# Mixer: turns and exponents as TensorE products with a step table

**Trace summary.** How to read it: one execution, slowest core, us unless ns; L and a number is a source line. 1 busy time by engine, 2 the same in 40 slices (tenths; PEclk the granted TensorE clock), 3 DMA queues, 4 the chain that set the end, 5 groups by cost and what they waited for, 6 DMA issues and landing times.

```text
span 348.7 us, 7729 instructions; the slowest of 8 cores (345.3 to 349.0 us)
## 1 busy us (share of the span) xinstructions
PE 277.2 (79%) x2432; PEld 258.0 (74%) x2432; DVE 255.8 (73%) x559; ACT 236.4 (68%) x600; POOL 55.9 (16%) x84
## 2 busy tenths in 40 slices
PE   0104122579899999998899989997999999999794
PEld 0103122478888999988899989997999999998684
DVE  3989979856777766663666657789986767779943
ACT  0899998346587788864666533998779788589300
POOL 2300000070013333310111000203334331000000
PEclk9999999999999999999999999999899999999989
DMA  4990000006539999991477720324699997333101
GB/s 117 285 234 10 0 0 2 5 13 172 150 123 230 259 264 266 247 269 41 140 218 211 208 73 2 64 59 64 123 208 219 226 206 140 94 108 122 69 0 62
DMA packets 18296, 46.23 MB, mean 133 GB/s; under 512 B 2000, under 2 KB 3152, under 8 KB 18256
## 3 DMA queue, kind: packets, MB, share of 16 engines
q0 software_dynamic: 10080, 19.93, 28.7%
q1 hardware_dynamic: 8176, 25.81, 23.3%
HBM read 45.20 MB, written 0.53 MB: 131 GB/s over the span
## 4 chain that ended last, share of the span: by engine, by line
PE 56%; ACT 20%; DVE 11%; issue 8%; DMA 3%; DVEq 0%; POOL 0%; ACTq 0%; POOLq 0%
PE psum L94 35%; PE psum L1182 10%; ACT e_v L1262 5%; ACT m_angle L516 4%; ACT m_z L526 4%; PE psum L1201 3%; DMA w_high<-weights 2%; PE psum L567 2%; DVE e_v L1352 2%; PE psum L961 1%; DVE e_v L1357 1%; PE psum L604 1%; PE psum L1146 1%; DVE w_low L206 1%; DVE m_z L322 1%
## 5 line engine op out<-in xcount | busy, mean ns | idle before, releaser
L1262 ACT ACTIVATE e_v<-e_second,e_first 128x128 f32<-128x128 f32 x224 | 69.1, 396 | 0.0
L1352 DVE SCALAR_TENSOR_TENSOR e_v<-e_v,e_tau 128x512 f32<-128x512 f32 x64 | 47.0, 752 | 14.5 <-ACT e_v L1262 14.1
L1182 PE MATMUL psum<-e_w,w_raw 128*128 128x258 f32 x224 | 54.9, 389 | 0.0
L94 PE MATMUL psum<-x_high,w_high 128*128 128x258 f32 x176 | 50.7, 288 | 1.1 <-DVE w_low L206 1.1
L247 POOL DMA_DIRECT2D d_low<-down_rows x32 | 28.1, 879 | 137.7 <-ACT d_low L241 137.7
L94 PE MATMUL psum<-x_low,w_high 128*128 128x258 f32 x176 | 49.8, 283 | 0.0
L94 PE MATMUL psum<-x_high,w_low 128*128 128x258 f32 x176 | 49.5, 281 | 0.0
L206 DVE TENSOR_TENSOR w_low<-w_raw,w_high 128x1024 fp32r<-128x1024 f32 x31 | 37.9, 1225 | 13.4 <-ACT w_high L201 13.4
L1182 PEld LDWEIGHTS psum<-e_w,w_raw 128*128 128x128 f32 x224 | 41.2, 194 | 4.9
L201 ACT CAST w_high<-w_raw 128x1024 fp32r<-128x1024 f32 x31 | 32.5, 1052 | 13.6 <-PE psum L94 9.2
L94 PE MATMUL psum<-x_high,d_high 128*128 128x258 f32 x128 | 40.3, 315 | 0.0
(11 more groups left out here) (230 smaller groups left out, 673.3 us busy)
## 6 DMA issues: line engine op xcount, KB each, us to landing
w_raw<-weights SPq DMA_DIRECT2D x47, 512.0 KB, 5.5
d_high<-down_rows POOLq DMA_DIRECT2D x32, 256.0 KB, 6.8
d_low<-down_rows POOLq DMA_DIRECT2D x32, 256.0 KB, 6.4
w_high<-weights POOLq DMA_DIRECT2D x3, 512.0 KB, 6.7
w_low<-weights POOLq DMA_DIRECT2D x3, 512.0 KB, 11.8
out<-tokens SPq DMA_DIRECT2D x4, 129.0 KB, 2.9
m_inputs<-mix SPq DMA_DIRECT2D x1, 259.0 KB, 3.1
e_keys<-keys SPq DMA_DIRECT2D x2, 128.0 KB, 4.7
```

What stands on the lines that cost most here:

```text
L94: last = pe.matmul(out, w, v, start=start and n == 1, stop=stop and n == 3 * len(terms))
L1182: last = pe.matmul(o, stream.raw(u, part, f), self.WF[:, c % self.WS], start=start, stop=stop)
L1262: made = act.activation(self.V[:, i % self.VS, h, r], self.S2[:, y * KH + h], ACT.Identity, bias=self.S1[:, y * KH + h, rg * self.RG + r:r ...
L1352: dve.scalar_tensor_tensor(a, a, self.TAU[:, y * KH + h:y * KH + h + 1], a, ALU.is_ge, ALU.mult).then_inc(self.kept, 1)
```

**Starting point.**

| | us |
|---|---|
| median of 3 runs (lowest, highest) | 349.39 (348.89, 349.87) |
| the profiled execution's own time | 351.36 |
| span of its slowest core (core 6) | 349.0 |
| spans of all cores | 345.3 to 349.0 |
| PE, DVE, ACT busy over the span | 277.2, 255.8, 236.4 |

**Reference program.**

```
dt = jnp.exp(log_dt)                       # 256 channels
Cc = C[..., 0] + 1j * C[..., 1]            # 256 channels x 64 states
w = -jnp.exp(log_w_real) + 1j * w_imag
dtA = w * dt[:, None]
K = dtA[:, :, None] * jnp.arange(L)        # L = 512
Cm = Cc * (jnp.exp(dtA) - 1.0) / w
K = jnp.einsum('chn,hnl->chl', Cm, jnp.exp(K))
h = 2 * K.real                             # 256 x 512
h = concat(cls_tok, h)
h = h + attention(layernorm(h))            # 16 heads of 128
h = h + experts(layernorm(h))              # 4 heads, top 8 of 128 x 128 keys, 4096 experts
```

**Change tried.**

- Each angle and each exponent is now a product on TensorE: the 64 channels of a group stand on the partitions of the weights (`m_turn_parts`, `m_decay_parts`, a high and a low part of the value in FP32R), and the moving side is a table `m_steps` (128 x 64 x 32, 1 MB) that holds step `b` at each channel's own row. A batch is 32 channels x 32 steps in two PSUM banks. Rounding is done in the same accumulation: constants of 1.5 * 2^23 are added and subtracted over all rows (`m_step_rows`), and the negated turns are then added. That is 10 matmuls of 512 columns for a batch of turns and 2 for one of exponents, 8 batches of each, on a ring of three pairs of banks.
- ScalarE reads each batch from PSUM with one sine, or one exponential, of 128 x 1024. It also copies out all of `m_u`; the vector engine keeps no angle and no rounding work. It makes the low parts, and leaves the last additions of the last doubling to TensorE, which transposes both terms into the same PSUM bank.
- 20 matmuls of the identity run on TensorE ahead of the first product.
- The three early weight negations of the scalar engine move from the start to between the first sines. Two more loads stand at the head of the GpSimd queue.

```diff
+    TURN_BANKS = (6, 7)
+    GROWN = 6
+    LAST = LEVELS - 1
+    WARM = 20
...
+        self.STEPS = sb("m_steps", [P, CHGRP, SPAN], F32R)
+        self.ROWS = sb("m_step_rows", [P, STEP_ROWS * P + 1], F32R)
+        self.TURN = sb("m_turn_parts", [P, 2, 2, 2, P], F32R)
+        self.DECAY = sb("m_decay_parts", [P, 2, 2, P], F32R)
...
+    def of_batch(self, t, m):
+
+        return t[:, m * self.HALVES:(m + 1) * self.HALVES].rearrange("p h b -> p (h b)")
+
+    def pair(self, n):
+
+        b = 2 * (n % self.PAIRS)
+        return self.core.PS[:, b:b + 2].rearrange("p b n -> p (b n)")
...
+        pool.dma_start(self.STEPS[:, :, :], self.steps).then_inc(self.steps_in, 16)
+        pool.dma_start(self.ROWS[:, :], self.step_rows).then_inc(self.rows_in, 16)
...
+    def both(self, t, rows):
+
+        return wide(t[rows].rearrange("p (g n) -> p g n", g=2)[:, :, :, None], [P // 2, 2, NST, 2])
+
+    def part(self, t, rows, j):
+
+        return t[rows, :, j].rearrange("p g (n r) -> p g n r", r=2)
+
+    def highs(self, act, t, source, done):
+        for j in range(2):
+            own = slice(j * CHGRP, (j + 1) * CHGRP)
+            last = act.copy(self.part(t, own, j), self.both(source, own))
+        last.then_inc(done, 1)
+
+    def lows(self, dve, t, source, highs, done):
+        dve.wait_ge(highs, 1)
+        for j in range(2):
+            own, other = slice(j * CHGRP, (j + 1) * CHGRP), slice((1 - j) * CHGRP, (2 - j) * CHGRP)
+            last = dve.tensor_tensor(self.part(t, other, j), self.both(source, own), self.part(t, own, j).bitcast(F32), ALU.subtract)
+        last.then_inc(done, 1)
+
     def multiply(self, dve, g):
 
         z = self.of_group(self.Z, g)
-        dve.wait_ge(self.decays, 1)
-        dve.wait_ge(self.rotations, g + 1)
-        dve.tensor_tensor(z, z, self.of_group(self.A, g), ALU.mult).then_inc(self.powers, 1)
+        dve.wait_ge(self.rotations, 2 * g + 2)
+        dve.wait_ge(self.decays, 2 * g + 2)
...
         dve.wait_ge(self.args, 3)
         quarter = step(dve.tensor_scalar(ANG[:, self.COS], ANG[:, self.ONE], 0.25, None, ALU.add))
+        self.lows(dve, self.TURN[:, 0], ANG[:, self.ONE], self.turn_highs, self.turn_lows)
...
+        self.lows(dve, self.DECAY, self.DR, self.decay_highs, self.decay_lows)
         dve.wait_ge(self.exps, 1)
...
+        link(dve.tensor_scalar(Q1, self.PI[:, self.LAST], -1.0, None, ALU.mult))
...
+            if k == self.LAST:
+                dve.tensor_tensor(self.X[:, 0, :, :, :, 0], wr, pr, ALU.mult)
+                dve.tensor_tensor(self.X[:, 1, :, :, :, 0], wi, pi, ALU.mult)
+                dve.tensor_tensor(self.X[:, 0, :, :, :, 1], wi, pr, ALU.mult)
+                dve.tensor_tensor(self.X[:, 1, :, :, :, 1], wr, wide(as_g(Q1)[:, :, None, :], s), ALU.mult).then_inc(self.levels, 1)
+                return
...
-        def angle_steps(steps):
-
-            dve.wait_ge(self.turned, 1)
-            for b in steps:
-                last = dve.tensor_scalar(self.A[:, :, b], core.PS[:, 1, 0:NCH], float(b), core.QUARTER, ALU.mult, ALU.add)
-            last.then_inc(self.dve_angles, 1)
-
-        def reduce_turns(g):
-
-            a, r = self.of_group(self.A, g), self.K[:, :, :].rearrange("p h b -> p (h b)")
-            if g:
-                dve.wait_ge(self.reduced, g)
-            else:
-                dve.wait_ge(self.dve_angles, 1)
-                dve.wait_ge(self.angles, 1)
-            dve.tensor_scalar(r, a, ROUND, None, ALU.add).then_inc(self.rounded, 1)
-            dve.wait_ge(self.rounded, g + 1)
-            dve.scalar_tensor_tensor(a, r, ROUND, a, ALU.subtract, ALU.subtract).then_inc(self.reduced, 1)
-
-        double(0)
-        angle_steps(range(self.DVE_STEPS))
-        double(1), double(2), double(3)
-        reduce_turns(0), reduce_turns(1)
-        for n in range(4, 8):
-            self.turned_in(dve, dve.tensor_copy, n, self.u_dve)
-        reduce_turns(2), reduce_turns(3)
+        for k in range(LEVELS):
+            double(k)
...
     def scalar(self, act, stream):
         core = self.core
         PS = core.PS
-        as_g = lambda ap: wide(ap.rearrange("p (g n) -> p g n", g=2)[:, :, :, None], [P, 2, NST, 2])
-        for u in range(stream.WHOLE, stream.READY):
-            stream.early_negative(act, u)
+
+        def turn_in(ns):
+            for n in ns:
+                g, a0 = n % 2, 4 * (n // 2)
+                act.wait_ge(self.u_turned, n + 1)
+                act.copy(self.U[:, g * P:(g + 1) * P, a0:a0 + 4],
+                         PS[:, self.TURN_BANKS[n % 2]].rearrange("p (a h) -> p h a", a=4)).then_inc(self.u_in, 1)
+
+        def rotations(batches):
+            for m in batches:
+                act.wait_ge(self.turns, m + 1)
+                act.activation(self.of_batch(self.R, m), self.pair(m), ACT.Sin, bias=core.QUARTER, scale=-TWO_PI).then_inc(self.rotations, 1)
+
+        def decays(batches):
+            for m in batches:
+                act.wait_ge(self.exponents, m + 1)
+                act.activation(self.of_batch(self.Z, m), self.pair(self.BATCHES + m), ACT.Exp).then_inc(self.decays, 1)
+
+        act.wait_ge(core.const_loaded, 16)
+        act.activation(self.FIRST[:, :], core.QUARTER, ACT.Tanh)
         act.wait_ge(self.args, 2)
-        act.copy(self.DUP[:, 2:4], as_g(self.DR[:, :]))
+        self.highs(act, self.DECAY, self.DR, self.decay_highs)
+        act.wait_ge(self.args, 3)
+        self.highs(act, self.TURN[:, 0], self.ANG[:, self.ONE], self.turn_highs)
         act.activation(self.TH[:, :], self.DR[:, :], ACT.Tanh, scale=0.5)
         act.activation(self.E0[:, :], self.DR[:, :], ACT.Exp).then_inc(self.exps, 1)
-        act.wait_ge(self.args, 3)
-        act.copy(self.DUP[:, 0:2], as_g(self.ANG[:, self.ONE])).then_inc(self.dup, 1)
+        act.wait_ge(self.turn_lows, 1)
+        act.activation(self.TURN[:, 1], self.TURN[:, 0].bitcast(F32), ACT.Copy, scale=-1.0).then_inc(self.turn_negated, 1)
         for k in range(LEVELS):
             act.activation(self.ER[:, k], self.DR[:, :], ACT.Exp, scale=float(SPAN << k))
         act.wait_ge(self.turns_in, 1)
         first = slice(0, self.POW)
         act.activation(self.SN[:, first], self.ANG[:, first], ACT.Sin, scale=TWO_PI).then_inc(self.sins, 1)
-        act.wait_ge(self.turned, 1)
-
-        def angles(steps):
-            for b in steps:
-                last = act.activation(self.A[:, :, b], PS[:, 0, 0:NCH], ACT.Identity, bias=core.QUARTER, scale=float(b))
-            return last
-
-        angles(range(self.DVE_STEPS, self.DVE_STEPS + 2))
         act.wait_ge(self.turns_in, 2)
         act.activation(self.SN[:, self.POW:], self.ANG[:, self.POW:], ACT.Sin, scale=TWO_PI).then_inc(self.sins, 1)
-        angles(range(self.DVE_STEPS + 2, SPAN)).then_inc(self.angles, 1)
-
-        def decay(steps):
-            for b in steps:
-                last = act.activation(self.Z[:, :, b], PS[:, 0, NCH:2 * NCH], ACT.Exp, scale=float(b))
-            return last
-
-        decay(range(0, SPAN // 2))
-        self.turned_in(act, act.copy, 0, self.u_act), self.turned_in(act, act.copy, 1, self.u_act)
-        decay(range(SPAN // 2, 3 * SPAN // 4))
-        self.turned_in(act, act.copy, 2, self.u_act), self.turned_in(act, act.copy, 3, self.u_act)
-        decay(range(3 * SPAN // 4, SPAN)).then_inc(self.decays, 1)
-        for g in range(NGRP):
-            a = self.of_group(self.A, g)
-            act.wait_ge(self.reduced, g + 1)
-            act.activation(a, a, ACT.Sin, scale=-TWO_PI).then_inc(self.rotations, 1)
+        for u in range(stream.WHOLE, stream.READY):
+            rotations((u - stream.WHOLE,))
+            stream.early_negative(act, u)
+        rotations(range(3, 6))
+        turn_in((0, 1))
+        rotations((6, 7))
+        decays((0, 1))
+        turn_in((2, 3))
+        decays((2, 3, 4))
+        turn_in((4, 5))
+        decays((5,))
+        turn_in((6, 7))
+        decays((6, 7))
         self.place(act, act.copy, 0, range(self.QUAD // 2), self.mixed_act)
 
     def tensor(self, pe):
         core = self.core
         PS = core.PS
+        const = lambda n: self.ROWS[:, n * P:(n + 1) * P]
+        ones = wide(self.ROWS[:, STEP_ROWS * P:], [P, BANK])
+
+        def wait_pair(n):
+
+            before = n - self.PAIRS
+            if before >= self.BATCHES:
+                pe.wait_ge(self.decays, before - self.BATCHES + 1)
+            elif before >= 0:
+                pe.wait_ge(self.rotations, before + 1)
+
+        def products(n, batch, weights):
+
+            bank, c = 2 * (n % self.PAIRS), self.HALVES * (batch % 2)
+            for x in range(2):
+                channels = slice(c + x * self.HALVES // 2, c + (x + 1) * self.HALVES // 2)
+                yield PS[:, bank + x], weights, self.STEPS[:, channels].rearrange("p h b -> p (h b)")
+
+        def turns(batches):
+            for m in batches:
+                g, j = m // 4, m // 2 % 2
+                wait_pair(m)
```

(154 more changed lines are left out.)

1 line of the change is left out of this document (removed).

**Forecast.** The forecast took ScalarE's mixer chain as the bound; with TensorE working beside it, small matmuls start at 49 us, not 58.6 us, and after 12.7 us the layer norm near 62 us, 9.5 us earlier: 340.0 us, range 336.0 to 346.0 us.

**Effect.** Run time went down by 4.0%.

The kernel after takes 335.44 us (median of 4, 335.30 to 335.83) against 349.63 us (median of 4, 348.89 to 349.97) for the kernel before in the same comparison: a ratio of 0.9596, 95% interval 0.9571 to 0.9621. That is 14.2 us faster. In most executions of the experiments further down the cores of one or both dies had a lower granted clock and a longer span, so the experiments are compared by the median span of those cores alone whose granted clock was above 0.94.

What follows compares the result with a forecast made beforehand.

Steps and rivals of the forecast that it cites:

- the price of TensorE's new work: Mixer: 0.51 ns a column, about 0.26 us per 512-column matmul; 80 for turns 21 us, 16 for exponents 4 us, transposes some 8 us.
- the middle of the mixer bound by ScalarE: Mixer before: ScalarE's angles, table loads and decays from 19.6 to 50.2 us, holding the first small matmul until 58.64 us.
- about 27 us of work without waits: ScalarE in the mixer: reads 17.1 us, copies about 5, negations 3.2, table load 1.28; from about 19 to near 46 us.
- TensorE end at 46 to 49 us: Mixer: TensorE's products and transposes from 12.5 us, with bank-ring waits and copies; small matmuls put at 49 us, not 58.6 us.
- The transposes, put at 8 us: TensorE in the mixer: transposes claimed to take some 8 us beside the turns and exponents.
- The start, forecast at 12.5 us: Mixer: TensorE's new work claimed to begin at 12.5 us.
- The forecast's own terms: TensorE in the mixer from 12.5 us: turns 21 us, exponents 4 us, transposes some 8 us, before waits and copies.
- 12.7 us from the first small matmul to the layer norm: Small-matmul stage (grow): claimed to keep its 12.7 us, so the layer norm starts near 62 us, 9.5 us earlier.
- the work behind only shift: After the layer norm's start: all later work claimed to shift with it, 9.5 us earlier.
- lose half a microsecond to the 1 MB table: Head of the kernel: could lose about half a microsecond where the 1 MB table competes with the first input.
- the negations as work: ScalarE in the mixer: three negations counted as 3.2 us within its 27 us.
- The strongest way to the other side: Mixer: stalls halve TensorE's rate, turns 42 us not 21, grow past 60 us, kernel about 353 us; chance of slower 0.10.

**Why the direction was right and the gain was larger.**

The main cause of the 14.2 us: the mixer's angles and decays were a chain of 61 narrow ScalarE pieces, rounding on the vector engine and late sines, which let the first small matmul begin at 59.1 us. In its place stand TensorE products in wide batches, each read once by ScalarE at the same time as the next is made, and the small matmuls begin at 45.1 us, 14.0 us earlier. All later work kept its own duration but for one table load: on core 4 the last additions of the kernel still stand 13.96 us earlier. The step of the forecast that failed is the price of TensorE's new work, which was put too high.

Point by point:

- **The forecast had the middle of the mixer bound by ScalarE, and all later work hanging on its end: right.** Nearly all of the attention's instructions on one core moved by 14.14 us. With ScalarE's wide reads cut into four again, the sines step by step in the old layout and TensorE untouched, the small matmuls came 5.4 us later and the spans grew by 5.7 us.
- **It gave ScalarE about 27 us of work without waits, from 19 us to 46 us: the end is near, partly by luck.** On core 4 ScalarE began its first wide sine at 19.45 us and ended its last exponential at 47.2 us, but 3.5 us of these 27.7 us were waits for TensorE, so the work itself was about 24.2 us.
- **It had TensorE end at 46 to 49 us, so that the small matmuls begin at 49 us: too late by 3.9 us, and this is the step that failed.** The mechanism held: with 32 more matmuls of 512 columns, 7.0 us of work, the small matmuls came 5.9 us later. The sizes were off. The forecast had scaled 132 ns for a matmul of 258 columns to 0.26 us for 512. A batch of ten took 2.24 us, 0.224 us each, so that 96 of them cost about 21.5 us in place of 25 us. An estimate from these two widths is 0.36 ns a column and 39 ns that do not grow with the columns; scaling by the columns alone counted that fixed part twice. For the constants over all rows the trace has four in 0.87 us, 217 ns each. The Trainium skill, "TensorE: Matmul & The Clock Gate", Part 1, has 215.7 ns from start to start for 512 columns at 2.4 GHz, and the trace agrees within 2 ns. The transposes, put at 8 us, took 1.03, 1.03, 1.91 and 1.94 us, 5.9 us in all, on core 0, whose granted clock did not fall among them: eight transposes that stood after idle time in the kernel before had taken 1.94 us, and eight that follow on other matmuls take 1.03 us. The start, forecast at 12.5 us, was at 13.4 us on the median core, 0.9 us later. The forecast's own terms end at 45.5 us and left 3.5 us for waits; the measured ones end at 40.8 us and leave 4.2 us for waits up to 45.0 us on core 0. So of the 3.9 us the matmuls account for 3.5 us and the transposes for 2.1 us, and the later start and the waits took 1.6 us back.
- **It kept 12.7 us from the first small matmul to the layer norm: right,** 12.5 us on the median core.
- **It let the work behind only shift: nearly.** A term was missing. The kernel before ended its mixer with sines, so the layer norm's logarithm had to load a function table first, 1.28 us on the chain. The mixer after ends with exponentials, and that load is gone. In the kernel before, with one exponential added after the last sine and nothing else, the stage from the layer norm's first matmul to the rescaled queries fell from 12.9 to 11.8 us on the median core; with the whole change the same stage takes 12.05 us, and on two cores still 12.7 us. The Trainium skill, "ScalarE: Activation LUTs", Table sets, names a set that holds both exponential and logarithm, and advises to batch calls by set; the trace agrees, as no load stands before the logarithm once an exponential has run.
- **It let the head lose half a microsecond to the 1 MB table: about half of that came.** The vector engine could begin on the first input at 4.47 us on the median core, against 4.17 us before; core 4 lost nothing (4.22 and 4.20 us), and in the five other kernels with the table the median was 4.2 to 4.4 us. But the early weights behind the table came later too, which the forecast did not look at: on core 4 they took up to 10.1 us from issue to landing, against 7.2 us before. Had the three early weight negations stayed at the head of ScalarE's work, it would have stood there for them: with them put back, the third early weight was ready at 18.36 us on core 4, where the kernel before began to negate it at 13.6 us, the small matmuls began at 54.0 us in place of 45.1 us, and the spans were 8.55 us longer. So over half of the gain hangs on moving 3.2 us of work. The forecast had counted the negations as work and not as a wait.
- **The strongest way to the other side was that TensorE runs the long products at half the rate because it stalls between them: it did not come.** On core 4 the granted clock was 0.50 to 0.64 from 14.2 to 18.0 us, which is 1.2 GHz for most of that time in place of 2.4 GHz, and two batches took 6.3 us in place of 4.5 us; from 18 to 34 us it was 1.00. Core 5 had the same fall; the other six had 1.00 from 4 to 38 us. The price that the forecast gave to this way, 353 us, does not follow from its own terms: 21 us more of turns behind a start of 49 us is 70 us, 11 us later than the kernel before, about 361 us. The 20 matmuls of warming are worth about 1 us: without them most of the first batch ran at half pace, from 13.1 us to about 16 us, the small matmuls began 0.8 us later and the spans were 1.2 us longer.
- What the forecast did not ask for is how much is left. With 7.0 us of TensorE's rounding work taken away the small matmuls came only 2.0 us earlier, and TensorE then waited for ScalarE's sines. The kernel after is balanced between the two.

**What to carry to other kernels.**

When a chain of narrow elementwise pieces is replaced by matmuls and wide reads, price the new matmul from its fixed part and its columns apart, and look at both engines of the new pair, for the slower one sets the pace and taking work from the other gives little. Ask of every instruction at the head of a queue what it waits for: three cheap negations in front of the chain cost 8.6 us in a kernel where their input came later. And look at which function table a stage leaves behind, since the next stage pays for the wrong one.

**What the runs showed of the hardware.**

- **A ScalarE piece costs by the layout of what it writes.** 256 elements a partition, 32 elements apart, stepped 0.478 us; 256 in one stretch stepped 0.265 us. The first figure is of sines that also read 32 apart. In the kernel before, which read PSUM in one stretch and wrote 32 apart, the step was 0.476 us for angles and 0.446 us for exponentials, against 0.265 us for exponentials that wrote in one stretch; so the writes alone make most of it. Reads 32 apart with writes in one stretch were not tried.
- **Pace and granted clock do not always agree in the records.** The first matmuls after idle time ran at half pace in a stretch that the profile gives a granted clock of 1.00 (without the warming, from 13.1 us: 0.50 and 0.43 us a matmul of 512 columns, and 0.22 us after 16.4 us). The layer norm's first eight matmuls took 2.08 us both in the kernel before, at a granted clock of 1.00, and in the kernel after on core 4, at 0.50. From 14.2 to 18.0 us of the kernel after the pace falls with the clock. Core 4 of the kernel after (us, busy time of PE, PEld, DVE, ACT and POOL with instructions, granted clock, DMA share, GB/s):

```profile
13.00:14.20 1.20, 1.08 (x5) 0.98 (x6) 1.20 (x7) 1.13 (x4) 0.00 (x0) 1.00 0.97 331
14.20:15.40 1.20, 1.20 (x6) 0.96 (x5) 1.20 (x5) 1.20 (x3) 0.00 (x0) 0.64 1.07 328
15.40:17.00 1.60, 1.60 (x5) 1.28 (x4) 1.60 (x4) 0.91 (x2) 0.00 (x0) 0.50 1.05 343
...
18.00:18.80 0.80, 0.80 (x5) 0.69 (x4) 0.80 (x3) 0.32 (x1) 0.00 (x0) 1.00 1.00 266
```

  Before the fall TensorE had stood idle from 10.8 to 13.1 us, between the warming and the first product, and then worked for about 1 us. The Trainium skill, "TensorE: Matmul & The Clock Gate", Part 1, has two states of this gate, 1.2 and 2.4 GHz, and says of a first burst that it runs at the lower one; the pace without the warming agrees, and the Trainium skill's caveat that the records of the gate are not always to be trusted fits the 1.00 that stands beside it. The kernel after also had 0.50 to 0.63 from 50 to 66 us on core 4, where the kernel before had 1.00 over the same work; from the first small matmul to the layer norm it took no longer for that (12.5 us and 12.6 us on the median core).
- **A long run of small matmuls has gaps that nothing in the program asks for, and their place is set by how many matmuls ran before.** In every kernel TensorE stopped for 0.7 to 2.8 us about every 128 of the 512 small matmul records. In the kernel after the first gap stood behind 144 of them on all eight cores. With 32 matmuls fewer in front (no rounding) it stood behind 176, 32 later; without the 20 matmuls of warming, which are 40 records, behind 184, 40 later; with 32 more (rounding twice) behind 112, 32 earlier, on five cores. On the other three 240 ran before the first gap. On core 4 of the kernel with the rounding done twice:

```profile
51.63 1.13 PE L655 MATMUL psum<-m_u,m_z 128*32 128x16 f32 x112
55.24 1.31 PE L655 MATMUL psum<-m_u,m_z 128*32 128x16 f32 x128 [2.48 <-issue]
59.07 1.90 PE L655 MATMUL psum<-m_u,m_z 128*32 128x16 f32 x127 [2.52 <-issue]
62.62 1.91 PE L655 MATMUL psum<-m_u,m_z 128*32 128x16 f32 x128 [1.65 <-issue]
66.17 0.45 PE L655 MATMUL psum<-m_u,m_z 128*32 128x16 f32 x17 [1.65 <-issue]
```

  Here a fourth gap stood before the last 17. The five cores with four gaps took 14.9 to 15.8 us from the first small matmul to the layer norm, the three with three gaps 11.8 to 12.4 us, with the same work in it. What TensorE waits for in these gaps no record shows.
